# Expert results stored in 2 KB runs, with the slots permuted to match

**Trace summary.** One profiled execution on the slowest core, in us unless ns is written; L12 is line 12 of the kernel. 1 busy time (PEld: TensorE's weight loads), 2 busy tenths in 40 slices (PEclk: granted clock), 3 DMA queues, 4 the chain that ended last, 5 costly groups with the idle time before them and its releaser, 6 DMA issues. The chain is left out here.

```text
span 1783.8 us, 45975 instructions
## 1 busy us (share of the span) xinstructions
PE 1379.6 (77%) x11754; PEld 966.6 (54%) x11755; DVE 1399.2 (78%) x4640; ACT 750.2 (42%) x1837; POOL 1149.0 (64%) x1257
## 2 busy tenths in 40 slices
PE   2998888888862859999962878787877886776776
PEld 1665555555541547888851545454544544554554
DVE  5688888888866459888874777777777776999997
ACT  1555555554531125555531444444443444333332
POOL 2037777777776743444427777777777742888884
PEclk9999999898975979999985777768887788789788
DMA  5432222222213746777752222222222210000000
GB/s 178 116 130 70 68 66 65 66 68 65 66 51 84 213 117 198 213 219 216 215 159 56 64 65 65 63 65 63 66 63 65 64 48 2 12 15 15 18 15 21
DMA packets 218820, 155.53 MB, mean 87 GB/s; under 512 B 93954, under 2 KB 201860, under 8 KB 217860
## 3 DMA queue, kind: packets, MB, share of 16 engines
q0 software_dynamic: 31744, 65.08, 12.4%
q1 hardware_dynamic: 113268, 44.61, 9.3%
q10 hardware_dynamic: 73744, 45.09, 8.7%
HBM read 87.55 MB, written 67.11 MB: 87 GB/s over the span
## 5 line engine op out<-in xcount | busy, mean ns | idle before, releaser
L383 POOL DMA_INDIRECT rows<-rows_out,slot x384 | 370.8, 966 | 132.9 <-issue 125.9
L371 POOL DMA_INDIRECT rows_in<-to_send,slot x324 | 315.0, 972 | 96.5 <-issue 92.3
L463 PEld LDWEIGHTS pt_ps<-const_sb,probs 128*128 128x128 f32 x1024 | 116.5, 149 | 226.4 <-issue 221.8
L675 DVE SCALAR_TENSOR_TENSOR x_all<-rows,weights,x_all 128x128 f32 (+1 forms) x384 | 133.5, 348 | 125.0 <-DMA rows<-rows_out,slot 122.2
L463 PE MATMUL pt_ps<-const_sb,probs 128*128 128x128 f32 x1024 | 177.6, 300 | 67.1 <-ACT probs_t L598 66.1
L1268 POOL DMA_DIRECT2D xin<-rows_in x224 | 120.6, 538 | 161.5 <-issue 151.5
L628 ACT ACTIVATE probs<-score_ps 128x512 f32<-128x512 f32 x256 | 142.7, 595 | 111.7 <-PE score_ps L440 108.4
L869 DVE TENSOR_REDUCE neg_max<-score_ps 128x8 bf16<-128x512 f32 x256 | 169.5, 684 | 24.7 <-PE score_ps L430 23.3
L504 PE MATMUL b_ps<-v_sb,probs_t 128*64 128x18 f32 x4096 | 170.5, 217 | 6.4 <-ACT probs_t L618 0.2
L430 PE MATMUL score_ps<-k_sb,q_sb 64*64 64x512 f32 x1024 | 173.2, 754 | 0.0
L504 PEld LDWEIGHTS b_ps<-v_sb,probs_t 128*64 128x64 f32 x4096 | 145.7, 143 | 39.5 <-issue 23.2
(11 more groups left out here) (239 smaller groups left out, 3274.6 us busy)
## 6 DMA issues: line engine op xcount, KB each, us to landing
rows_out<-yout ACTq DMA_DIRECT2D x112, 256.0 KB, 2.7
cx<-in_ctx SPq DMA_DIRECT2D x256, 64.0 KB
xin<-rows_in SPq DMA_DIRECT2D x224, 64.0 KB, 2.0
xin<-rows_in POOLq DMA_DIRECT2D x224, 64.0 KB, 2.8
rows<-rows_out,slot POOLq DMA_INDIRECT x384
rows_in<-to_send,slot POOLq DMA_INDIRECT x324, 2.2
x_all<-in_x SPq DMA_DIRECT2D x4, 1024.0 KB, 10.2
rows_in<-zeros ACTq DMA_DIRECT2D x4, 1024.0 KB, 5.7
```

The costliest lines, as they stand in the source:

```text
L371: pool.indirect_dma_start(M["rows_in"][:, :], bass.IndirectOffsetOnAxis(ap=slot[:, s.k % 4, j:j + 1], axis=0), to_send[:, s.k % 4, :], Non ...
L383: pool.indirect_dma_start(rows[:, s.k % 2, j, :], None, M["rows_out"][:, :], bass.IndirectOffsetOnAxis(ap=slot4[:, s.k % 4, j:j + 1], axis ...
L463: mm = pe.transpose(pt_ps[:, c, :], probs[:, (s.k - 1) % 2, (4 * r + c) * P:(4 * r + c + 1) * P], ident)
L675: v.scalar_tensor_tensor(out=xt, in0=rows[:, b, n - 1, :], scalar=at_tile(M["weights"], t)[:, n - 1:n], in1=xt, op0=ALU.mult, op1=ALU.add) ...
```

**Old kernel.**

- time, median of 3 runs: 1787.65 us (1785.76 to 1793.82)
- profiled execution: time, span: 1785.96 us, 1783.8 us
- expert stage, first to last store issued: 653.9 to 924.2 us
- gathers issued: 931.2 to 1453.0 us
- store of a group, 256 KB: x112, lands in 2.7 us
- mean granted TensorE clock: 0.86 of full

**Reference program.**

```python
topk_w, topk_i = lax.top_k(masked_scores, K)          # K = 6 of E = 64 experts
topk_w = topk_w / (topk_w.sum(axis=-1, keepdims=True) + 1e-08)
comb = zeros((T, E)).at[arange(T)[:, None], topk_i].add(topk_w)
h = silu(einsum('th,eih->eti', x, eg_w)) * einsum('th,eih->eti', x, eu_w)
routed = einsum('eti,ehi,te->th', h, ed_w, comb)
return shared + routed
```

**Modification.** The store writes each partition's four rows (one of each tile of the group) side by side, so that they form one run of 2 KB in rows_out, where before they were four rows of 512 bytes 128 rows apart. A result that lay in row p of tile u of a group now lies in row 4p + u of the group. So move_slots permutes every place by five more VectorE operations on 128 x 24 unsigned integers: bits 0 to 6 (the row in the tile) shifted up by two, bits 7 and 8 (the tile in the group) moved to bits 0 and 1, the higher bits kept. The first two operations do not depend on each other; each of the others waits for the one before it.

```diff
+        in_tile, tile_of = sb("in_tile", [P, 4, K], U32), sb("tile_of", [P, 4, K], U32)
-        moved = Event(ctx.enter_context(nc.semaphore("moved")), 0, T // 4 - 1, 3)
+        moved = Event(ctx.enter_context(nc.semaphore("moved")), 0, T // 4 - 1, 7)
...
                     act.dma_start(M["rows_out"][bass.ds(s.back(5).mul(4 * P), 4 * P), :]
-                                  .rearrange("(u p) d -> p u d", p=P),
+                                  .rearrange("(p u) d -> p u d", u=4),
                                   yout[:, (s.k - 1) % 4, :, :, :].rearrange("p a c d -> p (a c) d")).then_inc(rows_out.at(s), 16)
...
                     v.scalar_tensor_tensor(out=slots_of, in0=row_of[:, :, 0:K], scalar=float(-P), in1=slots_of,
                                            op0=ALU.add, op1=ALU.add).then_inc(moved.sem, 1)
+                    dve.wait_ge(moved.sem, moved.count(s, 3))
+                    v.tensor_scalar(in_tile[:, :, :], slots_of, P - 1, 2, ALU.bitwise_and, ALU.logical_shift_left)
+                    v.tensor_scalar(tile_of[:, :, :], slots_of, P.bit_length() - 1, 3, ALU.logical_shift_right,
+                                    ALU.bitwise_and).then_inc(moved.sem, 1)
+                    dve.wait_ge(moved.sem, moved.count(s, 4))
+                    v.tensor_scalar(slots_of, slots_of, 4 * P * (2 ** 20 // P - 1), None, ALU.bitwise_and)\
+                        .then_inc(moved.sem, 1)
+                    dve.wait_ge(moved.sem, moved.count(s, 5))
+                    v.tensor_tensor(in_tile[:, :, :], in_tile[:, :, :], tile_of[:, :, :], ALU.bitwise_or)\
+                        .then_inc(moved.sem, 1)
+                    dve.wait_ge(moved.sem, moved.count(s, 6))
+                    v.tensor_tensor(slots_of, slots_of, in_tile[:, :, :], ALU.bitwise_or).then_inc(moved.sem, 1)
```

**Outcome.** The kernel now needs 0.71% more time.

| | before | after |
|---|---|---|
| time, median of 6 runs | 1790.00 us (1785.76 to 1793.82) | 1802.91 us (1799.88 to 1805.48) |
| profiled execution, span | 1783.8 us | 1800.1 us |

The ratio is 1.0071 with a 95% interval of 1.0057 to 1.0086: slower by 0.7%, about 12.9 us. The two profiled executions differ by 16.3 us.

A forecast was written before the change was run, and what follows sets the result against it. In the expert stage VectorE was taken to bound 13 move steps, TensorE the later groups. 13 x 0.90 = 11.7 us, minus a microsecond or less at the last store, about +10.5 us: 1798 us, range 1790 to 1804.

The forecast's parts named there:

- The cost of a step: Expert stage, VectorE: four waits and one independent start delay the next copy 0.99 us in place of 0.09, +0.90 a step.
- How many steps pay: Expert stage: of 16 steps, three from 637 to 640 us cost nothing; 13 bounded by VectorE pay, 11.7 us in all.
- The store: Expert stage: 2 KB runs relieve DMA engines that end no wait there; can lower the DMA share.
- The saving at the last store: End of the expert stage: the new store shortens the last store by about a microsecond at most.
- The other side: Transposes and gathers: freed DMA engines cut VectorE's 122.2 us of waits for gathered rows by 12 us, ending at 1787 us.

**Why the prediction was right, and where its terms were off.**

**The main cause: slower, because of the small operations, as forecast.** The forecast was +10.5 us; the kernel went from 1790.00 to 1802.91 us, +12.9. The five small VectorE operations in each of 16 steps of the expert stage, the move steps, are the main cause: with them alone, writing to a scratch tile and the store left as it was, the kernel took 1803.87 us against 1787.78 for the kernel before beside it, ratio 1.0081 (1.0054 to 1.0108). VectorE bounds these steps, so what it is given is paid: TensorE fell from 8.82 to 6.88 us busy in 10 between 660 and 670 us, and from 660 to 700 us its matmuls' waits for VectorE grew from 2.1 to 11.1 us. With the longer stores kept and the permutation done once at the end of the stage the kernel took 1790.22 us, ratio 1.0013 (1.0000 to 1.0026), and the steps were as fast as before.

**The cost of a step.** Forecast: the chain delays the next copy by 0.99 us in place of 0.09, hence +0.90 a step. Measured: 1.03 in place of 0.09, with 0.21 us for a start behind a wait where the forecast had 0.20, and a step of 3.92 us in place of 2.95 in most of the loop; over the eleven steps between the copies to yout of step 4 and step 15 it was +11.0 us, 1.00 each. That the waits count and not only the operations was right too: with the same operations put between the large ones, the steps took 3.43 us and the kernel 1796.17 us against 1787.78, +6.4 by the ratio, half the loss.

The Trainium skill, VectorE: DVE Perf Modes, section The DRAIN you can't avoid, says that a semaphore between chained VectorE operations costs nothing extra, from eight copies that take 13.88 us with a semaphore behind each and also with one behind the last alone; its section Rules for kernel authors says to cut the number of operations and not the semaphores. On operations of 128 x 24 elements this case's trace does not agree: the next start comes 0.21 us later behind a wait and 0.08 to 0.09 without one. The measurement decides; for small operations the wait is the larger part of the price.

**How many steps pay.** The forecast took three steps as free, since VectorE ran ahead of the first rows from 637 to 640 us, and 13 as paying. Only two were free: in the kernel before, the first operation of step 2 ran at 639.72 us, but its maxima came at 645.78, behind the first product. Steps 2 to 4 cost 3.1 us between the two traces, of which about 1.5 belong to an early rise of TensorE's clock in the profiled execution of before. Against the kernel with the store alone changed, which had the late rise, it is 18.54 - 16.93 = 1.6 us: there VectorE waited 0.93 and 0.75 us for ScalarE's gate in two of these steps, and in the changed kernel these waits are gone, so part of the chain ran in their place. So the chain costs about 11.1 + 1.6 = 12.7 us where the forecast had 11.7.

**The store.** Forecast: shorter stores relieve a resource that ends no wait, and at most save a microsecond at the last one; 11.7 less that microsecond is 10.7 and not the 10.5 that was stated. This is the step that missed. The relief was real (DMA share 0.77 to 0.66, landing 2.7 to 2.4 us) and gained nothing in the stage, but the stores were not neutral: with the store alone changed the kernel took 1792.74 us, ratio 1.0022 (1.0009 to 1.0036), or +3.9 us. The traces place about 2 us of it: four later groups of tiles take 9.75 to 9.77 us in place of 9.685, and the register load behind TensorE's loop branch takes 0.82 to 0.83 us in place of 0.67 to 0.69. That this load sets the pace was not tried by itself. The rest of the 3.9 us is not placed, and it is not known how many of the executions of before had the early clock. Beside the five operations the store's cost does not show: 1802.91 us with the new store, 1803.87 with the old one. So the two losses measured alone, 14.5 and 3.9 us, must not be added. The saving at the last store is there, and small: from the last copy to the first gather it is 5.9 us in the changed kernel and 6.4 with the five operations and the old store.

The Trainium skill, Perfetto Trace Analysis, section DMA Optimizations, says that transfers under 2 KB carry a large overhead each and that joining them is the first remedy when a kernel is bound by DMA. The trace agrees on the overhead, by the share that fell at nearly the same 214 to 218 GB/s. Here the DMA engines, busy 0.77 of the time beside a TensorE that was busy 79.94 of 80 us, were not the bound.

**The other side.** The forecast's rival was that freed DMA engines shorten VectorE's 122.2 us of waits for gathered rows by 12 us. They were 120.3 us after, 123.1 with the store alone and 119.9 with the permutation at the end, and the gathers took 523 us from first to last in each, against 521.8 before. GpSimd's issues, 966 to 967 ns each, set that stage before and after.

**Still open.** From the last copy to the first gather it took 7.5 us before and with the store alone changed, 6.4 with the operations alone, and 5.9 in the changed kernel. The last two stores landed in 3.7 to 3.9 us in the first two profiles, in 2.3 to 2.7 with the operations alone and in 2.1 to 2.3 in the changed kernel, and the next stage began 0.5 to 0.8 us behind these landings in each. Why they land late in two of them was not followed further.

**What to carry to other kernels.**

Ask which engine bounds the very steps in which new small operations are put: 80 operations of 0.18 us cost about 12.7 us here because VectorE was 96% busy in just these steps. As one pass of 2.1 us at a place where VectorE was idle they cost nothing that could be told from the store's own cost (+2.3 us for both). Where they must stand among others, put each behind a large operation that does not depend on it, so that its wait is over when it comes; that halved the cost. The longer DMA runs lowered the DMA share by 0.11 and gained no time here, where TensorE, busy 79.94 of 80 us, did not wait for them: look for such a wait first, and not at the DMA share.

**What the runs showed of the hardware that was not expected.**

- A small VectorE operation (128 x 24, 0.17 to 0.18 us long) moves the next start by 0.08 to 0.10 us where nothing waits for it, and by 0.21 us where the next one waits for its semaphore.
- With stores of 256 KB in runs of 2 KB in place of 512 bytes, TensorE's register load behind a loop branch takes 0.82 to 0.83 us in place of 0.67 to 0.69, in all four kernels that have them, while the DMA engines are less busy and the bytes per second nearly the same. The second load of a round gets quicker, about 0.60 us in place of 0.68.
- The granted TensorE clock at the start of the stage stood at 0.50 (the 1.2 GHz level) after 18 to 20 us without matmuls and rose to full between 645 and 655 us; when it rises can differ between runs, and 1.5 us of the difference between two profiles came from that alone.
- In the changed kernel and with the operations alone the clock fell to 0.50 again near 672 us, for about 3 us, after TensorE had been busy 3.2 to 3.3 us in 5; with the operations alone it fell once more near 690 us. The steps that VectorE bounds did not lengthen by it (3.90 to 3.93 us).
